# Key replicas side by side: the one-hot writes of an adjacency build, in a graph network on one core

## The chip, the cores and the metric

The kernel runs on one core of a Trainium2 chip, as one launch. The metric is the device time of that launch in microseconds (us); the median of several runs is compared.

## What is computed

Two graph layers on 3125 nodes with 128 features, over 103125 edges sorted by their target node `dst`. Each edge has a source node `src` and one of four types `edge_type_4`. Cut to what matters:

```python
h = relu(layernorm(x))
# layer 0: twice a SAGE convolution, a batch norm between them
agg = segment_sum(x[src], dst);  mean = agg / max(cnt, 1)
out = mean @ W_l.T + b_l + x @ W_r.T;  out / max(norm(out), 1e-12)
x = x + layer0;  h = relu(layernorm(x))
# layer 1: three steps of a gated graph network
for _ in range(3):
    t = einsum('nd,kod->kno', h, W_et) + b_et[:, None, :]
    a = segment_sum(t[edge_type, src], dst)
    h = gru_cell(a, h)
x = x + sigmoid([h, features] @ i_w.T + i_b) * (h @ j_w.T + j_b)
```

## The kernel before

The sums over edges are done as dense products. For this the kernel first builds, from the edge list, matrices that hold how many edges run from each source node to each target node: one with all edges (kept in SBUF in `d_wide`) and one for each of the four types (`d_blk` as a staging buffer, then `adj` in HBM). All later aggregation is TensorE work: L511 and L512 for layer 0, L551 for the three steps of layer 1.

The build runs over 25 tiles of 128 target nodes. For every target node up to 64 edge slots are fetched (`indirect_dma_start`, L322, GpSimd's queue), turned so that slots lie along partitions (L370 on TensorE, L681 on ScalarE), and cut into keys by `keys_of_slots` (L969 to L996, VectorE) in three groups of 4, 10 and 11 tiles. One partition holds one edge slot of 64 pairs of target nodes (`PAIRS` = 64) per tile. A key has three parts, stored per pair in the not yet filled part of `d_wide`: `lows` (which of 32 four-byte lanes, bf16), `qs` (which of 25 lanes, bf16) and `us` (which of 7 lanes, int32). Beside them lie the words that are to be written, `w_low`, `w_typ`, `w_un` (32 bits each, read as fp32). Of `lows` there are `LREP` = 4 replicas and of `qs` `QREP` = 5, replica r less r times a constant, so that one instruction can test several lanes.

`tile_hots` (L1011 to L1041, VectorE) writes the one-hot matrices of a tile into `work`: per pair a row of 32 lanes of 32 bits, 128 bytes from the next pair's row. Eight `scalar_tensor_tensor` of 4 x 64 elements (L1024) cover the 32 lanes of the low part, five of 5 x 64 elements (L1030) the 25 lanes of the type part, seven of 64 elements (L1036) the last part. Each compares the keys with the number i and multiplies by the word. The rows of a tile are double buffered (b = j % 2).

TensorE multiplies the one-hots, one matmul per pair (L390), eight pairs to a group, eight groups to a tile, four groups in flight in PSUM. ScalarE evicts the typed part of every group (L694, 128x800) and for one group in four the untyped part (L692); VectorE evicts the untyped part of the other groups in `all_out` (L1003), which first waits for ScalarE's eviction of the same group (`typed_out`). The calls of `all_out` for tile j - 1 are placed by hand between the one-hots of tile j, as `turn()`. TensorE's next use of a PSUM pair waits for both evictions (`free_banks`). It starts a tile at `oh_ready`, after the last L1036.

SyncE stores each tile's typed part from `d_blk`, two buffers, with one DMA (L265). Between tile 7's store and tile 8's it writes the inverse counts to HBM, waits for that and reads them back (L271 to L276). GpSimd normalises the node rows meanwhile (L332 to L339). Layer 0 begins when the last tile is built.

Of the kernel before, what the change touches and what calls it, by code (L numbers as in the profile page):

```python
# [7 lines left out]
P = 128  # L8
# [20 lines left out]
ALU = mybir.AluOpType  # L29
# [42 lines left out]
PAIRS = P // 2  # L72
HQ = K * Q + Q
HL = P // 4
QL = Q
UL = -(-Q // 4)
LREP, QREP = 4, 5
# [14 lines left out]
BF16 = mybir.dt.bfloat16  # L92
# [4 lines left out]
def dense_kernel(nc, x, src_r, dst_r, typ_r, weights, biases, b_et, consts, out, redo):  # L97


    with ExitStack() as ctx:  # L100
# [32 lines left out]


        words_at = lambda a, n, dt: by_tile[:, :, a:a + n].bitcast(dt)
        lows = words_at(0, LREP * PAIRS * 2, BF16).rearrange("p j (r n) -> p j r n", r=LREP)
        qs = words_at(512, QREP * PAIRS * 2, BF16).rearrange("p j (r n) -> p j r n", r=QREP)
        us = words_at(1152, PAIRS * 4, I32)
        w_low, w_typ, w_un = (words_at(1408 + 256 * i, PAIRS * 4, I32) for i in range(3))

# [43 lines left out]
        low_lanes, high_lanes = lanes(0), lanes(1)  # L184
# [660 lines left out]
        def _(dve):  # L845
# [9 lines left out]
            def link(ins, ch=chain):  # L855
                ins.then_inc(s["dve_step"], 1)
                dve.wait_ge(s["dve_step"], ch.up())
# [111 lines left out]
            def keys_of_slots(c):  # L969

                m0, m1 = CHUNKS[c]
                j0, j1 = 2 * m0, min(2 * m1, Q)
                n = (j1 - j0) * PAIRS
                at = slice(j0, j1)
                dve.wait_ge(s["kt_copied"], kt_upto(c))
                xi = slots_t[:, 0:n]
                tiles = lambda a: a.rearrange("p (j n) -> p j n", n=PAIRS)
                t1 = slots_i[:, 0:n]
                link(dve.tensor_scalar(t1, xi, 4, HL - 1, ALU.arith_shift_right, ALU.bitwise_and))
                dve.tensor_copy(lows[:, at, 0, :], tiles(t1))  # L980
                link(dve.tensor_scalar(w_low[:, at, :], tiles(xi), 24, TWO, ALU.logical_shift_left, ALU.bitwise_and))
                dve.tensor_single_scalar(w_low[:, at, :], w_low[:, at, :], 133 << 23, ALU.bitwise_or)
                link(dve.tensor_single_scalar(t1, xi, 9, ALU.arith_shift_right))
                dve.tensor_copy(qs[:, at, 0, :], tiles(t1))
                for r in range(1, LREP):
                    dve.tensor_single_scalar(lows[:, at, r, :], lows[:, at, 0, :], float(r * HL // LREP), ALU.subtract)
                link(dve.tensor_scalar(w_typ[:, at, :], tiles(xi), 26, TWO, ALU.logical_shift_left, ALU.bitwise_and))
                for r in range(1, QREP):
                    dve.tensor_single_scalar(qs[:, at, r, :], qs[:, at, 0, :], float(r * QL // QREP), ALU.subtract)
                dve.tensor_scalar(w_typ[:, at, :], w_typ[:, at, :], unit_i, None, ALU.bitwise_or)  # L990
                link(dve.tensor_scalar(w_un[:, at, :], tiles(xi), 17, TWO, ALU.logical_shift_left, ALU.bitwise_and))
                dve.tensor_single_scalar(us[:, at, :], tiles(xi), 11, ALU.arith_shift_right)
                dve.tensor_scalar(w_un[:, at, :], w_un[:, at, :], unit_i, None, ALU.bitwise_or)
                link(dve.scalar_tensor_tensor(out=tiles(types_at[:, j0 * PAIRS:j1 * PAIRS]), in0=tiles(xi), scalar=float(KEY),
                                              in1=w_typ[:, at, :].bitcast(F32), op0=ALU.is_lt, op1=ALU.mult))
                dve.sem_inc(s["keys_clear"], 1)  # L996

            def all_out(j, g):

                dve.wait_ge(s["typed_out"], g + 1)  # L1000
                made = B[:, 2 * (g % 4):2 * (g % 4) + 2, 0:4 * HQ].rearrange("p h (i x) -> p x h i", i=4)
                at = slice((g - j * TG8) * GP, (g - j * TG8 + 1) * GP)
                dve.tensor_scalar(au16[:, j, :, at].rearrange("p q (h i) -> p q h i", h=2), made[:, K * Q:HQ], 64.0, None,  # L1003
                                  ALU.mult).then_inc(s["all_out"], 1)

            low_r = low_lanes.rearrange("p b n (r i) -> p b i r n", r=LREP)
            q_r = high_lanes[:, :, :, 0:QL].rearrange("p b n (r i) -> p b i r n", r=QREP)
            u_r = high_lanes[:, :, :, QL:QL + UL].rearrange("p b n i -> p b i n")
            bits = lambda a, j: a[:, j, :].bitcast(F32)

            def tile_hots(j):  # L1011


                b = j % 2
                if j >= 2:
                    dve.wait_ge(s["ps_ready"], (j - 1) * TG8)
                left = [g for g in range((j - 1) * TG8, j * TG8) if j and not act_takes(g)]

                def turn():
                    if left:  # L1020
                        all_out(j - 1, left.pop(0))

                for i in range(HL // LREP):
                    dve.scalar_tensor_tensor(out=low_r[:, b, i], in0=lows[:, j], scalar=float(i),  # L1024
                                             in1=bits(w_low, j).unsqueeze(1).to_broadcast([P, LREP, PAIRS]),
                                             op0=ALU.is_equal, op1=ALU.mult)
                    if i in (5, 7):
                        turn()
                for i in range(QL // QREP):
                    dve.scalar_tensor_tensor(out=q_r[:, b, i], in0=qs[:, j], scalar=float(i),  # L1030
                                             in1=bits(w_typ, j).unsqueeze(1).to_broadcast([P, QREP, PAIRS]),
                                             op0=ALU.is_equal, op1=ALU.mult)
                    if i in (1, 4):
                        turn()
                for i in range(UL):
                    ins = dve.scalar_tensor_tensor(out=u_r[:, b, i], in0=us[:, j, :], scalar=float(i), in1=bits(w_un, j),  # L1036
                                                   op0=ALU.is_equal, op1=ALU.mult)
                    if i == 3:
                        turn()
                ins.then_inc(s["oh_ready"], 1)  # L1040
                turn()  # L1041

            norm_stats(0, Q)
            norm_roots(0, Q)
            slots_of_node(0)
            keys_of_slots(0)
            tile_hots(0)
            slots_of_node(1)
            tile_hots(1)
            keys_of_slots(1)  # L1050
            norm_scales(1, 0, Q, H_SCALE)
            tile_hots(2)
            slots_of_node(2)
            tile_hots(3)
            keys_of_slots(2)

            mine = counted.bitcast(BF16)[:, 0:M2 * SLOTS]
# [197 lines left out]
            for c in range(NS):  # L1255
                at, z = slice(c * SC, c * SC + SIZES[c]), SIZES[c]
                dve.wait_ge(s["o_sig"], c + 1)
                dve.scalar_tensor_tensor(out=hT[:, at], in0=B[:, 2 * (c % 2) + 1, 0:z], scalar=bias[:, JB:JB + 1],
                                         in1=gate_of[c % 2][:, 0:z], op0=ALU.add, op1=ALU.mult).then_inc(s["o_done"], 1)
# [560 lines left out]
def gnn_kernel(nc, a, out):  # L1820

    with nc.sbuf_tensor("redo", [1, 1], I32) as redo:
        dense_kernel(nc, a["x"], a["src_r"], a["dst_r"], a["typ_r"], a["weights"],
                     a["biases"], a["b_et"], a["consts"], out, redo[:, :])
        general_kernel(nc, a["x"], a["src_c"], a["dst_c"], a["typ_c"], a["dst_r"], a["typ_r"], a["weights"],
                       a["biases"], a["b_et"], a["consts"][:, 0:3 * P + 1], out, redo[:, :])
# [43 lines left out]
```

## Time and profile before

| | before |
|---|---|
| median of 3 runs | 1574.39 us (1573.98 to 1575.67) |
| profiled execution, time | 1574.92 us |
| profiled execution, span | 1573.1 us |
| PE busy | 1355.0 us (86%) |
| DVE busy | 615.0 us (39%) |
| ACT busy | 379.5 us (24%) |
| POOL busy | 70.9 us (5%) |

PE is TensorE's matmul, PEld its weight load, DVE is VectorE, ACT ScalarE, POOL GpSimd, SP SyncE. L1024 is line 1024 of the kernel. A row of a timeline gives the start in us, the time from the first start to the last end of the merged instructions in us, engine, line, operation, output and input by the program's names, sizes, and the count. Consecutive instructions of an engine overlap in part, so the distance between starts is less than a duration. What stands in square brackets at the end is how long the engine was idle ahead of the row, and what ended that.

### The profile page before, as it was taken

How to read it: one execution, taken by the hardware profiler on the slowest of the kernel's cores; microseconds unless marked ns; L12 is line 12 of the kernel's file. 1: busy time of each engine (PE TensorE's matmuls, PEld its weight loads, DVE VectorE, ACT ScalarE, POOL GpSimd, SP SyncE). 2: the span in 40 equal slices, each digit the busy share in tenths (PEclk: the TensorE clock that was granted, in tenths of full speed). 3: DMA queues.
4: the chain of work that ended last, by engine and by line, in shares of the span. 5: the costliest groups of instructions: out<-in, count | busy, mean ns of one | idle time of the engine just before them, and what ended most of it. 6: DMA issues, size and time to landing. Idle time of an engine off the chain costs nothing.

```text
span 1573.1 us, 21351 instructions
## 1 busy us (share of the span) xinstructions
PE 1355.0 (86%) x8007; PEld 801.5 (51%) x8007; DVE 615.0 (39%) x1683; ACT 379.5 (24%) x761; POOL 70.9 (5%) x61
## 2 busy tenths in 40 slices
PE   1244656689999699999999899999998999999996
PEld 1233545554444365555555555555555555555553
DVE  5899979948676411111111211111112111111113
ACT  0344667732213411111111111111112111111111
POOL 3418000000000000000000000000000000000000
PEclk9855867789999699999999999999999999999997
DMA  6122554430100143333331333333332333333301
GB/s 211 55 84 89 178 236 191 187 126 1 41 1 0 47 192 124 125 125 126 122 125 58 125 125 125 125 125 125 125 125 88 135 126 125 122 124 127 122 31 42
DMA packets 25712, 176.46 MB, mean 112 GB/s; under 512 B 5883, under 2 KB 9250, under 8 KB 12738
## 3 DMA queue, kind: packets, MB, share of 16 engines
q1 hardware_dynamic: 24834, 175.01, 29.1%
q0 software_dynamic: 832, 0.85, 0.3%
q8 instruction: 27, 0.44, 0.1%
q14 instruction: 19, 0.16, 0.0%
HBM read 129.92 MB, written 45.93 MB: 112 GB/s over the span
## 4 chain that ended last, share of the span: by engine, by line
PE 75%; DVE 19%; DMA 2%; ACT 2%; SPq 1%; issue 1%; DVEq 0%; ACTq 0%
PE banks L551 51%; DVE d_work L1024 6%; DVE d_work L1030 4%; PE banks L566 4%; PE banks L511 4%; PE banks L512 4%; PE banks L574 2%; PE banks L575 2%; DVE d_wide L1003 2%; DVE d_work L1036 1%; PE banks L577 1%; PE banks L576 1%; DMA d_inv_dram<-d_inv_any 1%; DMA adj<-d_blk 1%; PE banks L450 1%
## 5 line engine op out<-in xcount | busy, mean ns | idle before, releaser
L551 PE MATMUL banks<-d_wide,d_rows 128*128 128x512 fp8e4 (+1 forms) x3750 | 819.4, 376 | 0.9 <-ACT d_wide L762 0.9
L551 PEld LDWEIGHTS banks<-d_wide,d_rows 128*128 128x128 f16 x3750 | 369.1, 99 | 395.5 <-issue 1.1
L390 PE MATMUL banks<-d_work 128*128 128x125 fp8e5 x1568 | 147.7, 273 | 132.7 <-DVE d_wide L1003 79.9
L1219 DVE SCALAR_TENSOR_TENSOR d_work<-banks,d_bias,d_work 128x128 f32<-128x128 f32 (+1 forms) x75 | 26.1, 348 | 497.8 <-ACT d_work L820 497.8
L390 PEld LDWEIGHTS banks<-d_work 128*128 128x128 fp8e5 x1568 | 130.2, 126 | 150.7 <-issue 67.1
L694 ACT ACTIVATE d_blk<-banks 128x800 uint16<-128x800 f32 x196 | 159.4, 840 | 114.6 <-PE banks L390 100.6
L819 ACT ACTIVATE d_work<-banks,d_brz 128x128 f32<-128x128 f32 (+1 forms) x75 | 27.4, 365 | 533.8 <-PE banks L577 533.8
L1024 DVE SCALAR_TENSOR_TENSOR d_work<-d_wide 128x256 int32<-128x256 bf16 x200 | 113.4, 706 | 0.2
L1211 DVE SCALAR_TENSOR_TENSOR d_blk<-banks,d_blk 128x128 f32 x72 | 21.0, 292 | 236.3 <-ACT d_blk L808 236.3
L566 PE MATMUL banks<-d_wide,d_w 128*128 128x128 f32 (+1 forms) x600 | 80.5, 278 | 0.0
L808 ACT ACTIVATE d_blk<-banks 128x128 f32 x72 | 20.0, 277 | 248.5 <-PE banks L559 248.5
L1030 DVE SCALAR_TENSOR_TENSOR d_work<-d_wide 128x320 int32<-128x320 bf16 x125 | 79.5, 746 | 0.0
L566 PEld LDWEIGHTS banks<-d_wide,d_w 128*128 128x128 f32 x600 | 74.2, 194 | 5.7
L574 PE MATMUL banks<-d_work,d_w 128*128 128x128 f32 (+1 forms) x300 | 59.7, 282 | 5.4 <-DVE d_work L1217 5.4
L574 PEld LDWEIGHTS banks<-d_work,d_w 128*128 128x128 f32 x300 | 52.4, 196 | 16.5 <-DVE d_work L1217 6.1
L1003 DVE TENSOR_SCALAR d_wide<-banks 128x200 uint16<-128x200 f32 x147 | 55.7, 379 | 13.1 <-ACT d_blk L694 13.1
L511 PE MATMUL banks<-d_wide,d_blk 128*128 128x512 fp8e4 (+1 forms) x175 | 60.3, 359 | 0.5 <-DVE d_blk L1133 0.5
L512 PE MATMUL banks<-d_wide,d_blk 128*128 128x512 fp8e4 (+1 forms) x175 | 60.2, 360 | 0.0
L511 PE MATMUL banks<-d_wide,d_xr 128*128 128x512 fp8e4 (+1 forms) x175 | 58.7, 352 | 1.2 <-ACT d_blk L694 1.2
L575 PE MATMUL banks<-d_blk,d_w 128*128 (+2 forms) x300 | 59.5, 281 | 0.0
L512 PE MATMUL banks<-d_wide,d_xr 128*128 128x512 fp8e4 (+1 forms) x175 | 58.6, 352 | 0.0
L575 PEld LDWEIGHTS banks<-d_blk,d_w 128*128 128x128 f32 x300 | 47.0, 198 | 0.0
(194 smaller groups left out, 1007.6 us busy)
## 6 DMA issues: line engine op xcount, KB each, us to landing
d_wide<-adj SPq DMA_DIRECT2D x73, 1600.0 KB, 6.8
adj<-d_blk SPq DMA_DIRECT2D x25, 1600.0 KB, 5.3
shifted<-d_blk SPq DMA_DIRECT2D x8, 408.0 KB, 4.3
d_blk<-d_inv_dram SPq DMA_DIRECT2D x2, 1600.0 KB, 9.6
out<-d_xr SPq DMA_DIRECT2D x6, 256.0 KB
d_w<-weights SPq DMA_DIRECT2D x1, 1088.0 KB
d_blk<-dst_r SPq DMA_DIRECT2D x2, 408.0 KB, 4.4
d_rows<-shifted,d_row_at POOLq DMA_INDIRECT x26, 2.5
```

What stands on the lines that cost most here:

```text
L390: ins = pe.matmul(B[:, 2 * (g % 4) + i // 4, (i % 4) * HQ:(i % 4 + 1) * HQ], oh_low[:, buf, n, :], oh_high[:, buf, n, 0:HQ], start=True, s ...
L511: pe.matmul(got, high[:, q, :], edges, start=q == 0, stop=False)
L512: ins = pe.matmul(got, low[:, q, :], edges, start=False, stop=q == Q - 1)
L551: ins = pe.matmul(B[:, bank, 0:K * few], part[:, q, :], a4[:, q, :, 0:few], start=q == 0 and part is hi, stop=q == last_q and part is lo)
L566: ins = pe.matmul(B[:, 7, 0:few], w[:, WET + k, :], sums[bank][:, k * few:(k + 1) * few], start=k == 0, stop=k == K - 1)
L574: pe.matmul(B[:, 3, m * P:m * P + few], w[:, WIH + m, :], aT[:, 0:few], start=True, stop=False)
L575: pe.matmul(B[:, 3, m * P:m * P + few], w[:, WHH + m, :], hT[:, at], start=False, stop=True)
L694: act.activation(stage16[:, j % 2, :, at].rearrange("p x (h i) -> p x h i", h=2), made[:, 0:K * Q], ACT.Copy, scale=64.0).then_inc(s["type ...
L819: act.activation(rT[:, 0:few], B[:, 3, 0:few], ACT.Sigmoid, bias=brz[:, 0:1]).then_inc(s["sig_done"], 1)
L1003: dve.tensor_scalar(au16[:, j, :, at].rearrange("p q (h i) -> p q h i", h=2), made[:, K * Q:HQ], 64.0, None, ALU.mult).then_inc(s["all_out ...
L1024: dve.scalar_tensor_tensor(out=low_r[:, b, i], in0=lows[:, j], scalar=float(i), in1=bits(w_low, j).unsqueeze(1).to_broadcast([P, LREP, PAI ...
L1030: dve.scalar_tensor_tensor(out=q_r[:, b, i], in0=qs[:, j], scalar=float(i), in1=bits(w_typ, j).unsqueeze(1).to_broadcast([P, QREP, PAIRS]) ...
```

## The change

The replicas of a key, which lay 64 elements apart (all pairs of replica 0, then all of replica 1), lie side by side, and replica r is less r instead of less r times 8 (or 5). An instruction of the one-hots then tests adjacent lanes: number i covers the lanes 4i to 4i + 3 of each pair (or 5i to 5i + 4), where it covered the lanes i, i + 8, i + 16, i + 24 (or i, i + 5, ..., i + 20). The words `w_low` and `w_typ` are repeated along the innermost dimension, where they were repeated along an outer one. The number of instructions, their elements and the result are the same.

```diff
-        lows = words_at(0, LREP * PAIRS * 2, BF16).rearrange("p j (r n) -> p j r n", r=LREP)
-        qs = words_at(512, QREP * PAIRS * 2, BF16).rearrange("p j (r n) -> p j r n", r=QREP)
+        lows = words_at(0, LREP * PAIRS * 2, BF16).rearrange("p j (n r) -> p j n r", r=LREP)
+        qs = words_at(512, QREP * PAIRS * 2, BF16).rearrange("p j (n r) -> p j n r", r=QREP)
...
-                dve.tensor_copy(lows[:, at, 0, :], tiles(t1))
+                dve.tensor_copy(lows[:, at, :, 0], tiles(t1))
...
-                dve.tensor_copy(qs[:, at, 0, :], tiles(t1))
+                dve.tensor_copy(qs[:, at, :, 0], tiles(t1))
                 for r in range(1, LREP):
-                    dve.tensor_single_scalar(lows[:, at, r, :], lows[:, at, 0, :], float(r * HL // LREP), ALU.subtract)
+                    dve.tensor_single_scalar(lows[:, at, :, r], lows[:, at, :, 0], float(r), ALU.subtract)
...
                 for r in range(1, QREP):
-                    dve.tensor_single_scalar(qs[:, at, r, :], qs[:, at, 0, :], float(r * QL // QREP), ALU.subtract)
+                    dve.tensor_single_scalar(qs[:, at, :, r], qs[:, at, :, 0], float(r), ALU.subtract)
...
-            low_r = low_lanes.rearrange("p b n (r i) -> p b i r n", r=LREP)
-            q_r = high_lanes[:, :, :, 0:QL].rearrange("p b n (r i) -> p b i r n", r=QREP)
+            low_r = low_lanes.rearrange("p b n (i r) -> p b i n r", r=LREP)
+            q_r = high_lanes[:, :, :, 0:QL].rearrange("p b n (i r) -> p b i n r", r=QREP)
...
                 for i in range(HL // LREP):
-                    dve.scalar_tensor_tensor(out=low_r[:, b, i], in0=lows[:, j], scalar=float(i),
-                                             in1=bits(w_low, j).unsqueeze(1).to_broadcast([P, LREP, PAIRS]),
+                    dve.scalar_tensor_tensor(out=low_r[:, b, i], in0=lows[:, j], scalar=float(LREP * i),
+                                             in1=bits(w_low, j).unsqueeze(2).to_broadcast([P, PAIRS, LREP]),
                                              op0=ALU.is_equal, op1=ALU.mult)
...
                 for i in range(QL // QREP):
-                    dve.scalar_tensor_tensor(out=q_r[:, b, i], in0=qs[:, j], scalar=float(i),
-                                             in1=bits(w_typ, j).unsqueeze(1).to_broadcast([P, QREP, PAIRS]),
+                    dve.scalar_tensor_tensor(out=q_r[:, b, i], in0=qs[:, j], scalar=float(QREP * i),
+                                             in1=bits(w_typ, j).unsqueeze(2).to_broadcast([P, PAIRS, QREP]),
                                              op0=ALU.is_equal, op1=ALU.mult)
```

## Rows read from the trace of the kernel before

**Rows 1.** The page, part 2: busy tenths in 40 slices of 39.3 us.
```profile
PE   1244656689999699999999899999998999999996
DVE  5899979948676411111111211111112111111113
```

**Rows 2.** The page, part 4: the chain that ended last, by line.
```profile
PE banks L551 51%; DVE d_work L1024 6%; DVE d_work L1030 4%; PE banks L566 4%; PE banks L511 4%; PE banks L512 4%; PE banks L574 2%; PE banks L575 2%; DVE d_wide L1003 2%; DVE d_work L1036 1%; PE banks L577 1%; PE banks L576 1%; DMA d_inv_dram<-d_inv_any 1%; DMA adj<-d_blk 1%; PE banks L450 1%
```

**Rows 3.** Window 205 to 325: busy per engine (instructions), granted clock, DMA share, GB/s.
```profile
205.00:325.00 120.00, 77.89 (x864) 68.58 (x864) 119.80 (x353) 93.83 (x140) 0.00 (x0) 0.74 0.44 184
```

**Rows 4.** Timeline of DVE, one tile of the build.
```profile
229.08 2.81 DVE L1024 SCALAR_TENSOR_TENSOR d_work<-d_wide 128x256 int32<-128x256 bf16 x6
231.72 0.36 DVE L1003 TENSOR_SCALAR d_wide<-banks 128x200 uint16<-128x200 f32 x1
231.99 1.06 DVE L1024 SCALAR_TENSOR_TENSOR d_work<-d_wide 128x256 int32<-128x256 bf16 x2
...
233.14 1.25 DVE L1030 SCALAR_TENSOR_TENSOR d_work<-d_wide 128x320 int32<-128x320 bf16 x2
234.23 0.36 DVE L1003 TENSOR_SCALAR d_wide<-banks 128x200 uint16<-128x200 f32 x1
...
236.42 0.65 DVE L1036 SCALAR_TENSOR_TENSOR d_work<-d_wide 128x64 int32<-128x64 int32 x4
236.95 0.35 DVE L1003 TENSOR_SCALAR d_wide<-banks 128x200 uint16<-128x200 f32 x1
...
237.90 2.80 DVE L1024 SCALAR_TENSOR_TENSOR d_work<-d_wide 128x256 int32<-128x256 bf16 x6
```

**Rows 5.** Single lines (count: shortest/median/longest ns), and twelve L934 in the timeline.
```profile
L1024 DVE SCALAR_TENSOR_TENSOR d_work<-d_wide x200: 572/615/8409, 47.1 to 320.5; 128x256 int32<-128x256 bf16 x100
L1030 DVE SCALAR_TENSOR_TENSOR d_work<-d_wide x125: 681/715/2727, 50.6 to 323.7; 128x320 int32<-128x320 bf16 x125
L963 DVE TENSOR_TENSOR d_rows<-d_rows,d_node_id x3: 484/809/936, 40.1 to 85.2; 128x256 int32<-128x256 int32 x1, 128x640 int32<-128x640 int32 x1, 128x768 int32<-128x768 int32 x1
L934 DVE BATCH_NORM_STATS2 d_st<-d_xr x50: 271/276/295, 33.3 to 536.1; 128x6 f32<-128x128 f32 x50
35.81 2.40 DVE L934 BATCH_NORM_STATS2 d_st<-d_xr 128x6 f32<-128x128 f32 x12
```

**Rows 6.** Timeline of SP and ACT about the inverse counts' round trip.
```profile
173.84 3.36 SPq L271 DMA_DIRECT2D d_inv_dram<-d_inv_any  x2
192.30 36.41 SPq L265 DMA_DIRECT2D adj<-d_blk  x5
204.33 2.29 ACT L694 ACTIVATE d_blk<-banks 128x800 uint16<-128x800 f32 x3 [13.27 <-DMA adj<-d_blk]
```

**Rows 7.** Timeline of DVE while GpSimd works on the node rows.
```profile
131.57 13.26 DVE L1024 SCALAR_TENSOR_TENSOR d_work<-d_wide 128x256 int32<-128x256 bf16 x6
```

**Rows 8.** Timeline of DVE where the second group's keys begin.
```profile
67.95 0.49 DVE L979 TENSOR_SCALAR d_rows<-d_rows 128x640 int32<-128x640 int32 x1 [2.02 <-ACT d_rows L681]
```

**Rows 9.** Timeline of PE, ACT and DVE at the start of a tile.
```profile
237.81 3.85 PE L390 MATMUL banks<-d_work 128*128 128x125 fp8e5 x40 [1.23 <-DVE d_work L1036]
238.93 2.46 ACT L694 ACTIVATE d_blk<-banks 128x800 uint16<-128x800 f32 x3 [1.25 <-PE banks L390]
240.53 0.36 DVE L1003 TENSOR_SCALAR d_wide<-banks 128x200 uint16<-128x200 f32 x1
241.50 2.31 ACT L694 ACTIVATE d_blk<-banks 128x800 uint16<-128x800 f32 x3
```

**Rows 10.** Key replicas: two timeline rows of DVE, and the lines L989 and L980.
```profile
44.78 0.63 DVE L989 TENSOR_SCALAR d_wide<-d_wide 128x256 bf16<-128x256 bf16 x4
71.97 1.03 DVE L989 TENSOR_SCALAR d_wide<-d_wide 128x640 bf16<-128x640 bf16 x4
...
L980 DVE CAST d_wide<-d_rows x3: 294/493/886, 42.6 to 98.1; 128x256 bf16<-128x256 int32 x1, 128x640 bf16<-128x640 int32 x1, 128x704 bf16<-128x704 int32 x1
```

## The prediction

> **What bounds the kernel now.** I read the page's slices first [rows 1]: until slice 9 DVE is the busy engine, from slice 9 on it is PE. The chain of work that ended last says the same by line [rows 2]: the products of L551 hold half the span, and the one-hot writes L1024, L1030 and L1036 some 11% (about 170 us), more than L1003 and everything else that DVE does. So the change acts in one stage, the build of 25 tiles between 47 and 330 us, and what it gives or costs there moves all that follows, which is PE's. The window 205 to 325 us [rows 3] shows who sets the pace in it: DVE is busy for 119.8 of 120 us, ACT for 94, PE for 78 at a granted clock of 0.74 (between its two levels, 1.2 and 2.4 GHz).
>
> Next the timeline of one tile on DVE [rows 4]. The reader is to take starts, not durations, because consecutive instructions overlap. Six L1024 take 231.72 - 229.08 = 2.64 us, 0.44 each; two L1030 take 1.09, 0.545 each; four L1036 take 0.53, 0.133 each; one L1003 takes 0.27. A tile is 8 x 0.44 + 5 x 0.545 + 7 x 0.133 + 6 x 0.27 = 8.80 us, and the next begins after 8.82: DVE has no gap. From 64 to 256 elements the step is 0.307 us for 192, and from 256 to 320 it is 0.105 for 64: 1.60 and 1.64 ns per element.
>
> **Removed: the lone-word writes.** L1024 and L1030 keep count, elements, operand types and arithmetic; only the order changes. Before, each written 32-bit word lies 128 bytes from the last; after, four or five adjacent words are written before the hop. What a dense order costs is bounded by rows of other lines [rows 5]. L963 is a two-source operation with dense output and a second source repeated along the innermost dimension, as w_low and w_typ will be: 484 ns at 256 elements, 936 at 768, so 0.88 ns per element and no sign that a repeated source costs anything. At 256 elements L1024's median is 615, so 0.131 more; at 320 a dense one would last 484 + 64 x 0.88 = 540, and L1030 lasts 715, 0.175 more. Taking that off the intervals gives 0.31 for L1024 and 0.37 for L1030. A second way: twelve L934 of 128 elements start (2.40 - 0.276) / 11 = 0.193 apart, and 0.193 + 128 x 0.88 ns = 0.306. For runs of four I take 0.31. For runs of five the ends are 0.37 and 0.545 (nothing gained); one word in five stays odd, and at the old price for that one, 64 x (1.62 - 0.88) ns = 0.05, I get 0.41, near the low end since L963 is nearest. Saved per tile: 8 x 0.13 + 5 x 0.135 = 1.7 us, so a tile takes 7.1 us on DVE. L1036 isn't touched and still writes lone words, at 64 elements.
>
> The rows say that lone words cost 1.6 ns and dense ones 0.9. The Trainium skill (Vector Engine (DVE) Microarchitecture Reference, 5.2 Measured stream behaviour on trn2) says that a port keeps its full rate only if elements come in runs of two or more adjacent 4-byte words starting on an 8-byte boundary, and measured about 1.7 ns for a destination that hops at every element, 1.05 for runs: by its figures as an estimate L1024 would save 256 x 0.65 = 0.17 us, a tile 2.2 us. Its runs from an odd word cost 1.3 ns, which speaks against runs of five.
>
> **Not all tiles give it.** A tile's typed half is stored by SP, with two buffers. After tile 7's store SP issues the inverse counts' write at 173.84, waits for it, reads it back and only then issues the store of tile 8 at 192.30 [rows 6]; ACT goes on at 204.33 after 13.27 us idle. That is 30.5 us of DMA from tile 7's end, whatever DVE does. ACT would be ready sooner and wait some 16 us. So the gain of the one-hots of tiles 9 and 10 and of six L1024 of tile 11 is lost. What remains: 9 tiles ahead and 13 behind, 22 x 1.7 = 37.4, and of tile 11 two L1024 and five L1030, 0.9: 38.3 us. GpSimd's three large operations hold DVE's one-hots from 131.57 on: six L1024 take 13.26 us there in place of 2.8 [rows 7], and the next two are held as well. That pause of some 16 us depends on GpSimd and is kept. Twice DVE waits behind the transposes of the next keys (2.02 us idle before L979 at 67.95 [rows 8], and once more at 97.55); three L1030 in front of each end in that wait: -0.8.
>
> **What is late next.** In a tile PE does 64 matmuls at 3.85 / 40 = 0.096 us, 6.2 us; ACT's eviction L694 repeats every (2.31 - 0.837) / 2 = 0.74 us when PE is ahead, with two L692 some 6.3 us per tile [rows 9]. Both are under 7.1. The handoffs get tight: L1003 waits for ACT's eviction of the same group. With PE starting at 237.81, ACT's first eviction starts at 238.93 and ends near 239.8; DVE's first L1003 now comes at 240.53 and would come at 239.75. Later groups keep 0.1 to 0.4 us. I allow 0.1 us per tile for this: -2.3. Nothing is moved past SP or POOL, and no semaphore is added.
>
> **Added: the key replicas get dearer.** L986 and L989 (7 operations for each of three groups of tiles: 256, 640, 704 elements per partition) write densely in bf16 now: at 640 they start (1.03 - 0.32) / 3 = 0.237 apart, at 256 0.137 apart, so 0.26 ns per element [rows 10]. After, they read and write with a step of 8 or 10 bytes. 7 x 1600 = 11200 elements. Ends: 0.52 ns, the slope of the cast L980 between 256 (294 ns) and 640 (493 ns): +2.9 us; 1.62 ns, the lone-word price: +15.2. I take 0.81, half the lone-word price since such one-source operations now handle several elements at a time: +6.2. The casts L980 and L984 (3200 elements) cost +0 to +3.5; I take 0.6, since their reads stay dense. All of it is bare: PE is idle or drained while keys are made. Sum +6.8, ends +2.9 and +18.7.
>
> That the packed mode goes is also the rule of the Trainium skill (VectorE: DVE Perf Modes, What auto-detection actually checks): four results per cycle need 16-bit operands at step 1, two per cycle need only one source in SBUF and matching outer dimensions. By it alone the replicas would cost the lower end, +2.9, and the forecast would be 4 us lower.
>
> **Sum.** 38.3 - 0.8 - 2.3 - 6.8 = 28.4 us. The profiled execution took 1574.92 us, span 1573.1 (1.8 around it); the median of the runs is 1574.39, 0.5 less. 1574.9 - 28.4 - 0.5 = 1546.0.
>
> **Rivals.**
> - Full dense price and cheap keys: runs of five at 0.37, keys +2.9: a tile saves 1.9, of which 0.2 go to handoffs: 22.6 x 1.9 = 43, less 0.8, 4.5 and 2.9 = 35: 1539. For it: L963. Against: the odd word. 0.17.
> - A new wait takes over: L1003 on ACT's eviction, because ACT starts a tile only 1.1 us after PE and the groups follow at PE's pace. With a period of 8.0 the tile saves 0.8: 22.6 x 0.8 = 18, less 0.8 and 6.8: 1564. For it: the tight first handoff. Against: both engines have 0.8 us spare. 0.12.
> - Keys at the upper end, +18.7 in place of 6.8: 1558. For it: both sides of L986 become scattered. Against: their elements stay 8 to 10 bytes apart, not 128. 0.12.
> - Slower than before: the 1.6 ns aren't the write's but come from the mix of bf16 and fp32 sources or the hop of 128 bytes itself, four or five words make no difference, and the keys' cost stands alone: 1574.4 + 6.8 = 1581. It decides from a saving under 6.8 / 22.6 = 0.30 us per tile, 23 ns per instruction. Against: L1036 has int32 and fp32 sources and the same slope fits it. 0.06.
> - My forecast: 0.53, with its own range of 1540 to 1553.
>
> 0.2% is 3.1 us, about what a measurement of this kernel can tell from no change. Faster than that: 0.93 (all but the fourth rival and a little of the second); slower: 0.05; within: 0.02. The range goes from 1535 (rival one with a full 2.1 us per tile) to 1562, which takes in the keys' upper end and half of the second rival.
>
> **What would show it.** In the changed profile's timeline of a tile between 205 and 325 us: six L1024 in about 1.9 us, two L1030 in 0.8, tile starts 7.1 apart; PE idle before L390 shorter. L1036 and L1003 keep 0.13 and 0.27 us. L986 and L989 start 0.4 to 0.6 apart at 640 elements. The wait of L694 for the store grows from 13.3 to about 16 us. L551 starts some 28 us earlier and its own 51% is the same time. I am wrong if L1024's starts stay 0.44 apart, if DVE shows idle before L1003 in every tile, or if the build's end moves and the total doesn't follow.

## The result, and the profile of the changed kernel

| | before | changed |
|---|---|---|
| median, us | 1574.66 (1573.98 to 1575.67) | 1551.52 (1551.09 to 1552.58) |
| profiled execution, time / span, us | 1574.92 / 1573.1 | 1552.58 / 1550.8 |
| DVE busy, us | 615.0 | 587.6 |
| first L511, end of the build, us | 330.40 | 306.28 |

The ratio is 0.9854 (95% interval 0.9836 to 0.9871): 23.1 us faster. The forecast was 1546.0 us, 28.4 us less.

The single lines of the changed kernel, in the form of [rows 5]:

```profile
L1024 DVE SCALAR_TENSOR_TENSOR d_work<-d_wide x200: 401/406/8005, 48.5 to 297.7; 128x256 int32<-128x256 bf16 x100
L1030 DVE SCALAR_TENSOR_TENSOR d_work<-d_wide x125: 469/474/6516, 51.2 to 300.2; 128x320 int32<-128x320 bf16 x125
L1036 DVE SCALAR_TENSOR_TENSOR d_work<-d_wide x175: 243/249/350, 53.2 to 301.9; 128x64 int32<-128x64 int32 x175
```

The medians of L1024 and L1030 fell from 615 and 715 ns to 406 and 474; L1036, untouched, stays. One tile on DVE, as in [rows 4]:

```profile
229.57 2.08 DVE L1024 SCALAR_TENSOR_TENSOR d_work<-d_wide 128x256 int32<-128x256 bf16 x6
231.57 0.35 DVE L1003 TENSOR_SCALAR d_wide<-banks 128x200 uint16<-128x200 f32 x1
...
232.79 0.87 DVE L1030 SCALAR_TENSOR_TENSOR d_work<-d_wide 128x320 int32<-128x320 bf16 x2
233.60 0.35 DVE L1003 TENSOR_SCALAR d_wide<-banks 128x200 uint16<-128x200 f32 x1
...
235.35 0.65 DVE L1036 SCALAR_TENSOR_TENSOR d_work<-d_wide 128x64 int32<-128x64 int32 x4
235.89 0.35 DVE L1003 TENSOR_SCALAR d_wide<-banks 128x200 uint16<-128x200 f32 x1
...
236.84 2.08 DVE L1024 SCALAR_TENSOR_TENSOR d_work<-d_wide 128x256 int32<-128x256 bf16 x6
```

L1024 starts 2.00 / 6 = 0.333 us apart (0.44 before), L1030 0.81 / 2 = 0.40 (0.545), L1036 0.135 (0.133). A tile takes 7.27 us in place of 8.82: 1.55 saved. Going from 256 to 320 elements costs 0.07 us, about 1.04 ns each, and 0.333 - 256 x 1.04 ns leaves some 0.067 per instruction. In every second L1030 all runs of five words start on an odd word. That shows nowhere: two of them in a row and the next three all start 0.40 apart.

The same kind of window as [rows 3], in the changed kernel (busy of PE, PEld, DVE, ACT, POOL, granted clock, DMA share, GB/s):

```profile
230.00:300.00 70.00, 42.89 (x626) 37.62 (x624) 70.00 (x248) 62.38 (x97) 0.00 (x0) 0.95 0.57 236
```

DVE still sets the pace, with no gap. ACT is at 89%. The granted clock is 0.95, against 0.75 in the same window of before; from 205 to 300 us it is 0.91. The key stage of the second group, which answers to [rows 8] and [rows 10]:

```profile
64.47 0.77 DVE L979 TENSOR_SCALAR d_rows<-d_rows 128x640 int32<-128x640 int32 x1 [2.17 <-ACT d_rows L681]
65.27 0.89 DVE L980 CAST d_wide<-d_rows 128x640 bf16<-128x640 int32 x1
...
67.44 1.06 DVE L984 CAST d_wide<-d_rows 128x640 bf16<-128x640 int32 x1
68.24 2.38 DVE L986 TENSOR_SCALAR d_wide<-d_wide 128x640 bf16<-128x640 bf16 x3
...
70.98 3.80 DVE L989 TENSOR_SCALAR d_wide<-d_wide 128x640 bf16<-128x640 bf16 x4
...
77.36 0.32 DVE L946 RECIPROCAL d_rstd<-d_rstd 128x25 f32<-128x25 f32 x1
```

From L979 to L946 it takes 12.89 us. Before, L979 started at 67.95 [rows 8] and the stage took 75.74 - 67.95 = 7.79 us:

```profile
75.74 0.32 DVE L946 RECIPROCAL d_rstd<-d_rstd 128x25 f32<-128x25 f32 x1
```

L986 starts (2.38 - 0.92) / 2 = 0.73 apart, L989 (3.80 - 1.18) / 3 = 0.87, against 0.24 before. The first group costs 1.2 us more (6.09 against 4.88), the third 6.8 (17.44 against 10.62): 13.1 us for the three. By the distances from each line's start to the next line's, L986 and L989 account for 10.2 of them and the casts L980 and L984 for 2.5, of which 1.8 fall in the third group.

The round trip of the inverse counts, as in [rows 6], and GpSimd's hold, as in [rows 7]:

```profile
171.62 3.35 SPq L271 DMA_DIRECT2D d_inv_dram<-d_inv_any  x2
187.20 119.37 SPq L265 DMA_DIRECT2D adj<-d_blk  x17
...
201.58 2.29 ACT L694 ACTIVATE d_blk<-banks 128x800 uint16<-128x800 f32 x3 [15.80 <-DMA adj<-d_blk]
...
135.92 8.34 DVE L1024 SCALAR_TENSOR_TENSOR d_work<-d_wide 128x256 int32<-128x256 bf16 x2
...
144.46 9.29 DVE L1030 SCALAR_TENSOR_TENSOR d_work<-d_wide 128x320 int32<-128x320 bf16 x2
```

ACT waits 15.80 us (13.27 before), and 201.58 - 171.62 = 29.96 us pass from the write to ACT's restart (30.49 before). GpSimd holds DVE for (8.34 - 0.74) + (9.29 - 0.87) = 16.0 us, again 16. One conflict went: GpSimd's subtraction L327, 1.9 us, fell on an L1030 of tile 1 before and now falls where DVE is mostly idle, because it starts 3.65 us later, behind GpSimd's DMA issues:

```profile
59.06 3.27 DVE L1030 SCALAR_TENSOR_TENSOR d_work<-d_wide 128x320 int32<-128x320 bf16 x2
59.30 1.92 POOL L327 TENSOR_TENSOR d_blk<-d_blk 128x816 int32<-128x816 int32 x1
```

```profile
61.95 0.35 DVE L1003 TENSOR_SCALAR d_wide<-banks 128x200 uint16<-128x200 f32 x1
...
62.95 1.92 POOL L327 TENSOR_TENSOR d_blk<-d_blk 128x816 int32<-128x816 int32 x1
```

(The first fence is of before, the second of the changed kernel.) Where the time went, by starts of the same instruction in both traces:

| mark, us | before | changed | gained so far |
|---|---|---|---|
| first L1024 of tile 0 | 47.13 | 48.52 | -1.4 |
| first L1024 of tile 4 | 113.23 | 118.08 | -4.9 |
| write of the inverse counts | 173.84 | 171.62 | 2.2 |
| ACT restarts at tile 10 | 204.33 | 201.58 | 2.8 |
| first L511 | 330.40 | 306.28 | 24.1 |
| first L551 | 549.3 | 527.0 | 22.3 |
| span | 1573.1 | 1550.8 | 22.3 |

Until tile 4 the change loses, until tile 10 it gains next to nothing, and 21.4 of the 24.1 us come from the 15 tiles behind. In these two profiles 1.8 us are given back right after the build. The first 10 us of layer 0, of the changed kernel and of before:

```profile
306.28:316.28 10.00, 10.00 (x39) 4.23 (x40) 0.00 (x0) 0.00 (x0) 0.00 (x0) 0.83 0.45 186
```

```profile
330.40:340.40 10.00, 10.00 (x47) 4.57 (x48) 0.00 (x0) 0.00 (x0) 0.00 (x0) 1.00 0.40 165
```

39 matmuls in place of 47: the granted clock falls to its lower level for some 3.5 us (eight matmuls start 0.43 apart, not 0.215), after PE had been idle for 2.09 us ahead of them. Before, it had been idle 1.16 us and no such fall followed. The idle time doesn't decide it: in the profiles of e1, e2, e8, e9 and e10 below PE is idle for the same 2.09 us there and the 10 us that follow are granted 1.00, while in e4 it is idle for 1.16 us and the fall comes (39 matmuls, clock 0.82). It is there in three of the 13 profiles, of the changed kernel, e4 and e7. There is one profile of each kernel, so whether the fall belongs to the kernel or to that one execution stays open.

### The profile page after: what moved, and what is told of

It is laid out like the page before. It is cut to its first block, busy times and chain, and to the rows that moved or that the text cites. A ratio compares the mean times of both kernels' runs of the same rounds, so it can differ in the third digit from the quotient of the medians.

```text
span 1550.8 us, 21351 instructions
## 1 busy us (share of the span) xinstructions
PE 1329.2 (86%) x8007; PEld 779.2 (50%) x8007; DVE 587.6 (38%) x1683; ACT 372.4 (24%) x761; POOL 72.2 (5%) x61
## 4 chain that ended last, share of the span: by engine, by line
PE 76%; DVE 16%; ACT 3%; DMA 3%; issue 1%; SPq 1%; DVEq 0%; ACTq 0%
PE banks L551 51%; PE banks L566 4%; PE banks L511 4%; PE banks L512 4%; DVE d_work L1024 4%; DVE d_work L1030 3%; PE banks L574 2%; PE banks L575 2%; DVE d_wide L1003 2%; DVE d_work L1036 1%; ACT d_blk L694 1%; PE banks L577 1%; PE banks L576 1%; DMA adj<-d_blk 1%; DMA d_inv_dram<-d_inv_any 1%
## 5 line engine op out<-in xcount | busy, mean ns | idle before, releaser
L551 PE MATMUL banks<-d_wide,d_rows 128*128 128x512 fp8e4 (+1 forms) x3750 | 819.2, 376 | 0.9 <-ACT d_wide L762 0.9
L551 PEld LDWEIGHTS banks<-d_wide,d_rows 128*128 128x128 f16 x3750 | 369.3, 99 | 395.2 <-issue 1.1
L390 PE MATMUL banks<-d_work 128*128 128x125 fp8e5 x1568 | 121.6, 244 | 134.3 <-DVE d_wide L1003 86.2
L390 PEld LDWEIGHTS banks<-d_work 128*128 128x128 fp8e5 x1568 | 108.0, 111 | 148.2 <-issue 65.9
L694 ACT ACTIVATE d_blk<-banks 128x800 uint16<-128x800 f32 x196 | 155.3, 860 | 98.4 <-PE banks L390 82.4
L1024 DVE SCALAR_TENSOR_TENSOR d_work<-d_wide 128x256 int32<-128x256 bf16 x200 | 78.8, 449 | 0.2
L1030 DVE SCALAR_TENSOR_TENSOR d_work<-d_wide 128x320 int32<-128x320 bf16 x125 | 62.3, 543 | 0.0
L511 PE MATMUL banks<-d_wide,d_xr 128*128 128x512 fp8e4 (+1 forms) x175 | 59.7, 358 | 2.1 <-ACT d_blk L694 2.1
L511 PE MATMUL banks<-d_wide,d_blk 128*128 128x512 fp8e4 (+1 forms) x175 | 60.3, 359 | 0.5 <-DVE d_blk L1133 0.5
L1003 DVE TENSOR_SCALAR d_wide<-banks 128x200 uint16<-128x200 f32 x147 | 51.4, 349 | 16.5 <-ACT d_blk L694 16.5
```

The lines of the kernel that those rows point to most:

```text
L390: ins = pe.matmul(B[:, 2 * (g % 4) + i // 4, (i % 4) * HQ:(i % 4 + 1) * HQ], oh_low[:, buf, n, :], oh_high[:, buf, n, 0:HQ], start=True, s ...
L511: pe.matmul(got, high[:, q, :], edges, start=q == 0, stop=False)
L551: ins = pe.matmul(B[:, bank, 0:K * few], part[:, q, :], a4[:, q, :, 0:few], start=q == 0 and part is hi, stop=q == last_q and part is lo)
L694: act.activation(stage16[:, j % 2, :, at].rearrange("p x (h i) -> p x h i", h=2), made[:, 0:K * Q], ACT.Copy, scale=64.0).then_inc(s["type ...
```

## The experiments

Each is compared with the kernel before, run beside it on the same chip. Differences are to that median of before (1576.11 us for e1 to e4, 1574.91 for e5 to e7, 1574.85 for e8 to e11), and 0.17% either way (2.7 us) is about their interval.

**One half at a time.** Each takes one half of the diff and leaves the other as before.

```diff
# e1: only the lows, low_r and L1024 lines of the change
+        lows = words_at(0, LREP * PAIRS * 2, BF16).rearrange("p j (n r) -> p j n r", r=LREP)
# e2: only the qs, q_r and L1030 lines
+        qs = words_at(512, QREP * PAIRS * 2, BF16).rearrange("p j (n r) -> p j n r", r=QREP)
```

> Only the low part (lows, L1024) is laid side by side, the type part (qs, L1030) stays as before. Theory: the gain is the one-hot write's, 1.6 ns per lone word against 1.04 in a run, and adds up by line. L1024 starts 0.334 us apart (0.44 before), L1030 stays at 0.545. A tile saves 8 x 0.106 = 0.85 us, over 22.3 tiles that aren't lost in the wait for the store: 18.9. The low keys cost 4.8 more (L980 and L986 in the changed trace against before). Time about 1574.7 - 18.9 + 4.8 = 1561. Rival: the gain comes from something that both parts share (the tile's period, ScalarE's or TensorE's pace): then one part alone gives either nearly all (1552) or nearly none (1575).

> Only the type part (qs, L1030), runs of five words, is laid side by side. Theory: L1030 starts 0.40 us apart (0.545 before), so a tile saves 5 x 0.145 = 0.73 us, over 23 tiles 16.7; its keys cost 7.9 more (L984 and L989). Time about 1574.7 - 16.7 + 7.9 = 1566. Rival: a run of five has one odd word at the old price, L1030 at 0.45 and 1572.

Measured: 1560.11 us (-16.0, ratio 0.9906) and 1565.31 us (-10.8, ratio 0.9942). A tile of each:

```profile
231.12 2.11 DVE L1024 SCALAR_TENSOR_TENSOR d_work<-d_wide 128x256 int32<-128x256 bf16 x6
233.13 0.38 DVE L1003 TENSOR_SCALAR d_wide<-banks 128x200 uint16<-128x200 f32 x1
...
234.35 1.29 DVE L1030 SCALAR_TENSOR_TENSOR d_work<-d_wide 128x320 int32<-128x320 bf16 x2
235.45 0.38 DVE L1003 TENSOR_SCALAR d_wide<-banks 128x200 uint16<-128x200 f32 x1
```

```profile
235.93 2.80 DVE L1024 SCALAR_TENSOR_TENSOR d_work<-d_wide 128x256 int32<-128x256 bf16 x6
238.57 0.36 DVE L1003 TENSOR_SCALAR d_wide<-banks 128x200 uint16<-128x200 f32 x1
...
239.99 0.89 DVE L1030 SCALAR_TENSOR_TENSOR d_work<-d_wide 128x320 int32<-128x320 bf16 x2
240.78 0.37 DVE L1003 TENSOR_SCALAR d_wide<-banks 128x200 uint16<-128x200 f32 x1
```

In the first L1024 starts 0.335 apart and L1030 0.55, in the second 0.44 and 0.40. The gain goes by line, and a run of five costs no more per element than one of four. The sum, 26.8, is more than the 23.1 of both, but within what the intervals of the three allow together.

**The keys alone, and the scatter moved to the read.** e3 stores the keys side by side and leaves the one-hots' writes in the old order; e4 leaves the keys as before and writes in runs, so the first source is read with a hop.

```diff
# e3, against before, with the changed storage of lows and qs
-                                             in0=lows[:, j], scalar=float(i),
+                                             in0=lows[:, j].rearrange("p n r -> p r n"), scalar=float(i),
# e4, against the changed kernel, with the old storage
-                                             in0=lows[:, j], scalar=float(LREP * i),
+                                             in0=lows[:, j].rearrange("p r n -> p n r"), scalar=float(LREP * i),
```

> The keys lie side by side, but the one-hots are written in the old order, lone words 128 bytes apart, and read the keys with a step of 8 or 10 bytes. Theory: the one-hots' intervals stay at 0.44 and 0.545, the key stages cost 12.7 us more, and 2 us may come back where GpSimd's subtraction (L327) no longer falls into a one-hot: 1585 to 1588. Rival (the gain is in how the sources are read): the keys' new storage alone makes L1024 faster than 0.44.

> The keys are stored as before (dense writes, replicas 64 elements apart), the one-hots are written in runs of four and five, and the first source is read with a hop of 128 bytes from replica to replica. The keys' extra cost is gone. If only the write side pays for scattered words, L1024 starts 0.334 and L1030 0.40 apart and the time is 1574.7 - 22.6 x 1.54 = 1540. If a scattered read costs as much as a scattered write (my expectation), L1024 stays at 0.44 or above, L1030 at 0.545 or above, and the time is 1574 to 1580: nothing is gained by moving the scatter from one port to the other.

Measured: 1587.71 us (+11.6, ratio 1.0083) and 1591.16 us (+15.1, ratio 1.0104). In e3:

```profile
231.42 2.93 DVE L1024 SCALAR_TENSOR_TENSOR d_work<-d_wide 128x256 int32<-128x256 bf16 x6
234.12 0.42 DVE L1003 TENSOR_SCALAR d_wide<-banks 128x200 uint16<-128x200 f32 x1
```

L1024 starts (234.12 - 231.42) / 6 = 0.45 apart: the new storage by itself makes no one-hot faster. Its key stages cost 13.1 us, as in the changed kernel, and the 11.6 measured agree within the interval. The 2 us expected from L327 did not come back: it starts at 60.60 there and still falls on an L1030 (two take 3.32 us). e4, one tile:

```profile
234.77 3.12 DVE L1024 SCALAR_TENSOR_TENSOR d_work<-d_wide 128x256 int32<-128x256 bf16 x6
237.78 0.38 DVE L1003 TENSOR_SCALAR d_wide<-banks 128x200 uint16<-128x200 f32 x1
...
239.32 1.33 DVE L1030 SCALAR_TENSOR_TENSOR d_work<-d_wide 128x320 int32<-128x320 bf16 x2
240.54 0.39 DVE L1003 TENSOR_SCALAR d_wide<-banks 128x200 uint16<-128x200 f32 x1
```

0.50 and 0.61: (0.502 - 0.067) / 256 = 1.70 ns per element. A source read with a hop at each element costs a little more than a result written so (1.6 ns), and the run took 11 us more than my upper figure. So the change needs both: keys side by side and words side by side.

**How long a run must be.** Only `LREP` and the places of the interleaved evictions differ from the changed kernel (and for eight, the place of `lows` in the free part of `d_wide`).

```diff
-LREP, QREP = 4, 5
+LREP, QREP = 2, 5        # e6;  8, 5 in e7
-                    if i in (5, 7):
+                    if i in (11, 15):        # e6;  (2, 3) in e7
```

> LREP = 2: the low part is written by 16 instructions of 128 elements, in runs of two adjacent words on 8-byte boundaries. Theory (two adjacent words are enough for the full rate): an interval of 0.067 + 128 x 1.04 ns = 0.20 us, 16 of them 3.2 us against 2.67; less 2 of 3 L986, some 3 us saved in the keys. Per tile +0.53, over 22.5 tiles +12 - 3: 1560. Rival (a run must fill 16 bytes): 0.03 + 128 x 1.62 ns = 0.24 us, 16 of them 3.8: 1574.

> LREP = 8: the low part is written by 4 instructions of 512 elements, in runs of eight words. Theory (interval = 0.067 us + 1.04 ns per element, whatever the run from two on): 0.60 us, 4 of them 2.40 against 2.67: -0.27 per tile, -6 over 22.5 tiles; four more L986 per group of keys cost 4 x (0.31 + 0.73 + 0.86) = +7.6 or somewhat more: 1553 to 1555. If longer runs were cheaper per element than four, L1024 would be under 0.58.

Measured: 1559.25 us (-15.7, ratio 0.9901) and 1569.36 us (-5.6, ratio 0.9966).

```profile
232.62 2.50 DVE L1024 SCALAR_TENSOR_TENSOR d_work<-d_wide 128x128 int32<-128x128 bf16 x12
235.05 0.35 DVE L1003 TENSOR_SCALAR d_wide<-banks 128x200 uint16<-128x200 f32 x1
```

```profile
235.20 1.88 DVE L1024 SCALAR_TENSOR_TENSOR d_work<-d_wide 128x512 int32<-128x512 bf16 x3
237.00 0.35 DVE L1003 TENSOR_SCALAR d_wide<-banks 128x200 uint16<-128x200 f32 x1
...
71.55 4.58 DVE L986 TENSOR_SCALAR d_wide<-d_wide 128x640 bf16<-128x640 bf16 x3
```

Runs of two start 2.43 / 12 = 0.20 us apart, runs of eight 1.80 / 3 = 0.60, as 0.067 us + 1.04 ns per element says. Two adjacent words are enough. e7's total missed its expectation by 15 us: with eight replicas the keys lie 16 bytes apart, and an L986 of 640 elements starts (4.58 - 1.84) / 2 = 1.4 us after the last, not 0.73. The cost of the replicas grows with the step: 0.24 us dense, 0.73 at 8 bytes, 0.87 at 10, 1.4 at 16. My expectation took the 8-byte price. The 21 L986 of e7 take 25.8 us against 5.7 for the nine of the changed kernel, 12.6 more than the 7.6 allowed, and the casts L980 another 2.0: that is the miss.

**The keys' cost, off the path or dense.** e5 and e8 let ScalarE make the replicas of the second and third group; e9 makes them on VectorE by one dense operation.

```diff
# e5, e8: ScalarE, after the fourth group of tiles 1 and 3 (e5), of tiles 1, 3 and 5 (e8)
+                    for r in range(1, n):
+                        act.activation(of[:, at, :, r], of[:, at, :, 0], ACT.Copy, bias=float(-r)).then_inc(s["reps_made"], 1)
# VectorE
+                if j in (4, 14):
+                    dve.wait_ge(s["reps_made"], (LREP + QREP - 2) * (1 if j == 4 else 2))
# e9: of is lows with n_of = LREP, then qs with QREP; L980, L984, L986 and L989 go
+                    dve.tensor_tensor(of[:, at, :, :], tiles(t1).unsqueeze(3).to_broadcast([P, j1 - j0, PAIRS, n_of]),
+                                      iota[:, 0:n_of].unsqueeze(1).unsqueeze(1).to_broadcast([P, j1 - j0, PAIRS, n_of]),
+                                      ALU.subtract)
```

> As the changed kernel, but the replicas 1 and up of the second and third group of keys are made by ScalarE (14 activations with bias -r) in its pauses after the fourth group of tiles 1 and 3; the first group's stay on VectorE. Theory: the keys' extra cost lies bare on VectorE. L986 and L989 take 2.2 + 3.5 us of VectorE in the second group of keys and 2.6 + 4.2 in the third, 12.4 in all, and all goes but what ScalarE delays: 1551.5 - 12.4 + 1 = 1540, tile period 7.28 unchanged. Rival: what ends the stage is fixed elsewhere (GpSimd's node rows, the round trip to HBM ahead of tile 8), or ScalarE's 14 operations push its evictions back: 1546 or more.

> As e5_act_replicas, but ScalarE's 14 replica operations (1.7 us each there, seven in one piece of 11.7 us pushed tile 1's evictions back) are spread: three after the fourth group of tile 1, four after that of tile 3, seven after that of tile 5, which is where GpSimd's large operations hold VectorE and ScalarE is idle. Theory: all of the 12.4 us that L986 and L989 lay bare comes back, not only the 9.4 of e5: 1542 - 3.3 = 1539. Rival: e5 was held by something else and this gives 1542 again.

> As the changed kernel, but all replicas of a group, replica 0 too, are made by one tensor_tensor for lows and one for qs (key repeated along the innermost dimension less 0, 1, 2, ...), which writes densely. Theory: the keys' extra cost is that of scattered two-byte accesses, so the dense operation runs at 1.04 ns per element although it has 4 or 5 times the elements of one L986: 1600 x 4 x 1.04 + 0.2 = 6.9 us for lows against 8.1 now, 1600 x 5 x 1.04 + 0.2 = 8.5 for qs against 11.9: 1551.5 - 4.6 = 1547. Rival: bf16 output interleaved or a repeated first source costs extra per element, above 1.2 ns: 1551 or more.

Measured: 1542.10 us (-32.8, ratio 0.9797), 1538.08 us (-36.8, 0.9772) and 1546.55 us (-28.3, 0.9829). In e5 seven replicas in one piece push tile 1's next evictions to 79.73 us; spread, they cost nothing that can be seen:

```profile
68.38 11.66 ACT L689 ACTIVATE d_wide<-d_wide 128x640 bf16<-128x640 bf16 x7
79.73 2.41 ACT L702 ACTIVATE d_blk<-banks 128x800 uint16<-128x800 f32 x3
```

```profile
68.79 4.53 ACT L688 ACTIVATE d_wide<-d_wide 128x640 bf16<-128x640 bf16 x3
94.63 7.31 ACT L688 ACTIVATE d_wide<-d_wide 128x640 bf16<-128x640 bf16 x4
124.94 12.81 ACT L688 ACTIVATE d_wide<-d_wide 128x704 bf16<-128x704 bf16 x7
```

(e5, then e8.) e8 is 13.7 us better than the changed kernel by the two differences, for 12.4 us of L986 and L989 taken off VectorE; its profile also lacks the fall of the clock after the build (1.8 us). e9's operation handles 2560 elements in 2.74 us, 1.04 ns each above the 0.067, though it has four times the elements of one L986:

```profile
64.94 2.83 DVE L981 TENSOR_TENSOR d_wide<-d_rows,d_con 128x2560 bf16<-128x2560 int32 x1
67.68 0.49 DVE L986 TENSOR_SCALAR d_wide<-d_rows 128x640 int32<-128x640 int32 x1
```

So the keys' extra time comes from the scattered accesses (e9), and it lies bare on VectorE (e8).

**The round trip ahead of tile 10.** Two stores are issued before the wait.

```diff
                   .then_inc(s["inv_written"], 16)
+            for j in range(8, 10):
+                store(j)
             sp.wait_ge(s["inv_written"], 32)
...
-            for j in range(8, Q):
+            for j in range(10, Q):
```

> As the changed kernel, but SyncE issues the stores of tiles 8 and 9 between the inverse counts' write and the wait for it, so the round trip no longer holds them. Theory: the 15.8 us that ScalarE waits ahead of tile 10 are that round trip's, which swallows the gain of about 2.6 tiles; without it the pause is under 2 us and the time 1551.5 - 14 = 1537.5. Rival: the stores themselves are the bound (25 of 1600 KB, 5.3 us each, plus two broadcasts) and a pause of 8 us or more comes back at tile 12: 1545.

> e8_act_spread and e10_trip_split together. Theory: the two savings lie in different stretches and add up: 1551.5 - 12.4 - 14 = 1525. Rival: with the earlier node rows of GpSimd and no pause at tile 10 the stores or ScalarE become the bound and they don't add: 1530 or more.

Measured: 1543.67 us (-31.2, ratio 0.9808) and 1529.78 us (-45.1, ratio 0.9720; interval 0.9704 to 0.9736). In e10:

```profile
193.26 2.30 ACT L696 ACTIVATE d_blk<-banks 128x800 uint16<-128x800 f32 x3 [4.61 <-DMA adj<-d_blk]
...
209.23 2.29 ACT L696 ACTIVATE d_blk<-banks 128x800 uint16<-128x800 f32 x3 [2.81 <-DMA adj<-d_blk]
```

The 15.80 us became 4.61 + 2.81, 8.4 less, and the time fell by 8.1 more than the changed kernel's. SyncE's wait was about half of the pause. The rest, which I had put at under 2, are two stores that land late (their median from issue to landing is 5.9 us in e10): that of tile 8, issued at 180.96, takes 12.3 us, while the write of the counts is under way (11.7 to 15.1 us to land), and that of tile 10, issued at 199.76, takes 9.5, while the two broadcasts land (up to 15.6 us). So e10 at 1543.67 is near its rival (1545) and 6 us above its theory (1537.5), and e11 at 1529.78 missed the 1525 of its theory by 5. Yet the savings add up: the parts as measured give 23.1 + 13.7 + 8.1 = 44.9 for e11, which gained 45.1. e11 is the fastest kernel of this study.

## Why the prediction was right or wrong

- **The bound and the mechanism** held: DVE without a gap, lone words dear, runs cheap, L1003 and L1036 unchanged. e1, e2 and e3 show that the gain goes by line and needs the new order of the writes; e4 shows that a scattered read takes it back.
- **The price of a dense write** was a little too low: 0.31 us taken, 0.333 measured; 0.41 taken for five, 0.40 measured. A tile saves 1.55, not 1.7: over 22.6 tiles 3.4 us. That the first way came so near is luck. Its slope of 0.88 ns rests on the 484 ns of L963 at 256 elements, which are an outlier: the same instruction lasts 408 to 425 ns in the twelve other profiles, and with 417 the slope is 1.01. The first way would then have given 0.44 - (0.615 - 0.417) = 0.24 us, far too low, because it takes a difference of durations off a distance of starts: L1024's duration fell by 0.209 us, its distance by 0.107. The second way, from starts, would have given 0.193 + 128 x 1.01 ns = 0.32. The odd word of a run of five costs nothing.
- **The term that was mis-sized** is the key replicas: +6.8 forecast, +13.1 measured, inside the ends of 2.9 and 18.7. For L986 and L989 it is +6.2 against +10.2: the step that failed is "half the lone-word price since such one-source operations now handle several elements at a time". At steps of 8 and 10 bytes and 640 elements they ran at (0.73 - 0.067) / 640 = 1.04 and (0.87 - 0.067) / 640 = 1.26 ns per element, not 0.81; at 704 elements they start 0.87 and 1.04 us apart, 1.14 and 1.38 ns. For the casts it is +0.6, "since their reads stay dense", against +2.5: their scattered writes cost too. The 0.52 ns that the prediction drew from the condition for two results per cycle (the Trainium skill, VectorE: DVE Perf Modes, What auto-detection actually checks) did not show in the time.
- **What is not gained** came nearly as worked out: ACT's wait at tile 10 grew to 15.8 us ("some 16"), from the inverse counts' write to the restart it is 30 us again, and GpSimd holds DVE for 16 us. e10 shows by removal that SyncE's wait costs 8 us of the total. The 0.8 us for the two waits behind the transposes were not lost: from the last L1003 to L979 it takes 2.52 and 2.40 us, 2.37 and 2.96 before.
- **The second rival**, a new wait of L1003 on ACT, did not come. The handoffs I allowed 2.3 us for took nothing. That PE's groups came faster (granted clock 0.95 in this stretch, not 0.75) may be why; no run changes the clock alone.
- **Not foreseen**: +2 us where L327 no longer meets a one-hot, and -1.8 us by the fall of the clock at the start of layer 0 in the profile.

Together: -3.4 - 6.3 + 2.3 + 0.8 + 2.0 - 1.8 = -6.4. The gain fell short of the forecast by 5.3 us in the medians and by 6.1 in the two profiled executions (1574.92 - 1552.58 = 22.3 gained), which these terms describe; 0.3 us are not assigned. So the small error of the total is partly luck: errors of 11.5 us one way meet 5.1 us the other way.

Against the Trainium skill (Vector Engine (DVE) Microarchitecture Reference, 5.2 Measured stream behaviour on trn2): the full rate from two adjacent words on agrees (0.20 us for 128 elements in e6), as does 1.7 ns for a source that hops (1.70 in e4). Its 1.30 ns is for pairs from an odd word on both sources; for a result written in runs of five, which the prediction held it against, no such price appeared. The prediction's estimate of 2.2 us per tile from the section's figures should read 8 x 0.17 + 5 x 0.21 = 2.4 us, an estimate from its 0.65 ns per element; 1.55 was measured, because the 256 elements saved only 0.42 ns each (0.107 us).

## What to carry to other kernels

Take the price of a strided write from distances of starts at several sizes: at 64 elements nothing shows (0.133 us, where 0.067 us + 1.04 ns per element gives 0.134), and each element beyond costs 0.6 ns more than in a run. Arrange the innermost dimension so that the result comes in runs of at least two words and the first source is read without a hop (here it was dense, and each word of the second was repeated); then ask who has to prepare that layout, with what step, and whether that work lies bare, since here it took back over a third of the gain (13.1 of some 35 us) until another engine did it. A gain ahead of a fixed wait is lost: look for the round trip that the faster engine will reach sooner.

## What the runs showed of the hardware that I had not expected

- One-source bf16 operations slow down with the step of their elements: at 640 elements the starts lie 0.24 us apart dense, 0.73 at 8 bytes, 0.87 at 10, 1.4 at 16. ScalarE pays too: in e8 three of 640 elements at 8 bytes take 4.53 us and four at 10 bytes 7.31, 1.5 and 1.8 each, where its dense L677 of 640 elements (int32 to fp32) lasts 0.75.
- Writing four times the elements densely (2.74 us, e9) was as fast as one cast and three scattered subtractions.
- The granted clock fell to its lower level for some 3.5 us at the start of layer 0, although the build ahead of it had run at a higher granted clock than before (0.95 against 0.75). It cost 1.8 us there. Three of the 13 profiles have it, whatever the idle time ahead (1.16 or 2.09 us).
- The granted clock of the build rose as the tile got shorter: in the window 230 to 295 us it is 0.70 in e4, 0.76 before, 0.82 in e2, 0.86 in e1 and 0.95 in the changed kernel.
- The 256-element L963 lasted 484 ns in one profile and 408 to 425 in twelve: a single duration can be 16% off.
